# Reciprocal directly behind the normalisation, norm loads behind the reciprocals' spread, and most of the last projection moved up, in an attention and spectral-mixing block

### What does this kernel compute?

```
x = tokens                                        # (8, 512, 128)
h = rmsnorm(layernorm(x)) * norm_w
q, k, v = heads(h @ Wq), heads(h @ Wkv)           # 16 q heads, 8 kv heads, 64 each
q, k = l2norm(q) * (q_gamma + 1) * 8, l2norm(k) * (k_gamma + 1) * 8
sim = tanh(q @ k.T / 50) * 50 / 8;  attn = softmax(causal(sim))
x = x + layernorm(merge(attn @ v) @ Wout)
y = real(ifft(fft(layernorm(x)) @ W)) + bias
x = x + layernorm(y)
```

### What was edited?

On VectorE the reciprocal of pair i-1 is taken in stage i directly behind the normalisation, ahead of the first sums; before, it stood at the start of the stage after, behind those sums and the stage's layer-norm work. On the queue a load of norms waits until the spread of the reciprocals issued ahead of it has landed, and the residual and token loads come behind the first norm loads. In batch 7 the residual and its statistics move behind the reciprocal. In the tail three groups of transposes go, and the last projection is split: chunks 0 to 2 run ahead of the last weighing, chunk 3 behind it, all in a score buffer.

```diff
--- before.py
+++ after.py
@@ -278,28 +278,36 @@
                     sp.dma_start(scale[i % 2][h * DH:(h + 1) * DH, :, :].rearrange("p k n -> p (k n)"),
                                  rn_of[row:row + 1, :].broadcast_to([DH, 3 * N])).then_inc(scale_done[i % 2], 16)
 
+            def spread_landed(b, i):
+                wait(sp, spread_done, 32 * (PAIRS * b + i + 1))
+
             def iteration(b, par, post, late, prep, ahead):
                 p, nb = b - 1, b + 1
+                if post:
+                    store_den(p, 2)
+                    spread_den(p, 2)
+                store_norms(b, 1)
+                if post:
+                    spread_landed(p, 2)
+                spread_norms(b, 2)
                 if post:
                     load_residual(p)
                 if b <= B - 4:
                     load_tokens(b + 3, 1 - par)
                 if post:
-                    store_den(p, 2)
-                    spread_den(p, 2)
-                store_norms(b, 1)
-                spread_norms(b, 2)
-                if post:
                     store_den(p, 3)
                     spread_den(p, 3)
+                    spread_landed(p, 3)
                 spread_norms(b, 3)
                 store_den(b, 0)
                 spread_den(b, 0)
                 if prep:
                     store_norms(nb, 0)
+                    spread_landed(b, 0)
                     spread_norms(nb, 0)
                 store_den(b, 1)
                 spread_den(b, 1)
+                spread_landed(b, 1)
                 if prep:
                     spread_norms(nb, 1)
                 if late:
@@ -311,6 +319,7 @@
             load_tokens(2, 0)
             store_norms(0, 0)
             spread_norms(0, 0)
+            wait(sp, scale_done[0], 32)
             spread_norms(0, 1)
             batches(iteration)
             load_residual(B - 1)
@@ -491,7 +500,7 @@
 
                 wait(pe, tanh_done, UNITS * UN * B)
                 for _ in range(n):
-                    pe.transpose(score[0][:, 0, 0:P], ident[:], ident[:])
+                    pe.transpose(score[0][:, 0, 3 * P:], ident[:], ident[:])
 
             def last_fan(g):
 
@@ -502,13 +511,15 @@
                     mm = pe.matmul(score[1][:, g, t * P:(t + 1) * P], fan[:, g, t, :], rden[:], start=True, stop=True)
                 mm.then_inc(last_fanned, 1)
 
-            def last_project(half):
-                wait(pe, o_done, PAIRS * B)
-                for t in (2 * half, 2 * half + 1):
-                    for c in range(4):
-                        mm = pe.matmul(acc[:, half, (t % 2) * P:(t % 2 + 1) * P], oT[:, c, t * P:(t + 1) * P], w_out[:, c, :],
-                                       start=(c == 0), stop=(c == 3))
-                mm.then_inc(last_op, 1)
+            def last_project(chunks):
+                wait(pe, o_done, PAIRS * (B - 1) + max(chunks) + 1)
+                for half in range(2):
+                    for t in (2 * half, 2 * half + 1):
+                        for c in chunks:
+                            mm = pe.matmul(score[0][:, half, (t % 2) * P:(t % 2 + 1) * P], oT[:, c, t * P:(t + 1) * P],
+                                           w_out[:, c, :], start=(c == 0 and t % 2 == 0), stop=(c == 3 and t % 2 == 1))
+                    if 3 in chunks:
+                        mm.then_inc(last_op, 1)
 
             def last_mixing(half):
                 wait(pe, x1_done, T * (B - 1) + 2 * (half + 1))
@@ -519,7 +530,7 @@
                 wait(pe, *copied("last_x1T", half))
                 for n in range(2):
                     t = 2 * half + n
-                    mm = pe.matmul(score[0][:, half, n * P:(n + 1) * P], x1T[:, t * P:(t + 1) * P], mix[:],
+                    mm = pe.matmul(score[0][:, half, (n + 2) * P:(n + 3) * P], x1T[:, t * P:(t + 1) * P], mix[:],
                                    start=True, stop=True)
                 mm.then_inc(last_mix, 1)
 
@@ -606,15 +617,12 @@
             mixing(B - 2)
             last_warm(LAST_WARM)
             values(B - 1, UN - 2)
-            last_warm(LAST_WARM)
             denominators(B - 1, PAIRS - 1)
             values(B - 1, UN - 1)
-            last_warm(LAST_WARM)
             for g in range(G):
                 last_fan(g)
-            last_warm(LAST_WARM)
-            for half in range(2):
-                last_project(half)
+            last_project((0, 1, 2))
+            last_project((3,))
             for half in range(2):
                 last_mixing(half)
 
@@ -816,12 +824,17 @@
                         rstd(0, b + 2, EPS_RMS_LN)
                     if late and i == 2:
                         rstd(3, b - 2, EPS_LN)
-                    if post and i == 3:
+                    if i == 3:
+                        if not prep:
+                            rstd(1, p, EPS_LN)
+                        elif post:
+                            rstd(2, p, EPS_LN)
+                    mask(b, G * i)
+                    if i == 3 and not prep:
                         rstd(2, p, EPS_LN)
-                    mask(b, G * i)
                     if ahead and i == 1:
                         center_tokens(b + 2)
-                    if post and i == 2:
+                    if post and prep and i == 2:
                         rstd(1, p, EPS_LN)
 
             rstd(0, 0, EPS_RMS_LN)
@@ -1049,7 +1062,7 @@
                 wait(ve, r_loaded, 16 * B)
                 for n in range(2):
                     t = 2 * half + n
-                    ve.scalar_tensor_tensor(out=x1[(B - 1) % 2][:, t, :], in0=acc[:, half, n * P:(n + 1) * P],
+                    ve.scalar_tensor_tensor(out=x1[(B - 1) % 2][:, t, :], in0=score[0][:, half, n * P:(n + 1) * P],
                                             scalar=ln[1][3][:, t:t + 1], in1=xres[(B - 1) % 2][:, t, :], op0=ALU.mult,
                                             op1=ALU.add).then_inc(x1_done, 1)
 
@@ -1059,18 +1072,13 @@
                 wait(ve, res_free, 16 * B)
                 for n in range(2):
                     t = 2 * half + n
-                    ve.scalar_tensor_tensor(out=y[:, t, :], in0=score[0][:, half, n * P:(n + 1) * P],
+                    ve.scalar_tensor_tensor(out=y[:, t, :], in0=score[0][:, half, (n + 2) * P:(n + 3) * P],
                                             scalar=ln[2][3][:, t:t + 1], in1=bias_all[:], op0=ALU.mult,
                                             op1=ALU.add).then_inc(y_done, 1)
 
             def iteration(b, par, post, late, prep, ahead):
                 p, nb = b - 1, b + 1
                 for i in range(PAIRS):
-                    if prep or i == 0:
-                        if i >= 2:
-                            invert(b, i - 2)
-                        elif post:
-                            invert(p, i + 2)
                     if i == 0:
                         inverse_norms(b, 1)
                         if b == 0:
@@ -1081,7 +1089,7 @@
                     elif i == 2:
                         if prep:
                             inverse_norms(nb, 0)
-                    elif post:
+                    elif post and prep:
                         first_residual(p)
                         x1_stats(p)
                     if prep:
@@ -1102,10 +1110,18 @@
                             invert(b, i - 1)
                         else:
                             invert(p, PAIRS - 1)
+                        if i == 3:
+                            first_residual(p)
+                            x1_stats(p)
                     if i < 3:
                         normalize(b, i + 1)
                     elif prep:
                         normalize(nb, 0)
+                    if prep:
+                        if i >= 1:
+                            invert(b, i - 1)
+                        elif post:
+                            invert(p, PAIRS - 1)
                     sums(b, G * i)
                     if i == 0:
                         if b == 0:
@@ -1141,7 +1157,7 @@
             second_residual(B - 2)
             for half in range(2):
                 wait(ve, last_op, half + 1)
-                stats_half(1, half, lambda t: acc[:, half, (t % 2) * P:(t % 2 + 1) * P])
+                stats_half(1, half, lambda t: score[0][:, half, (t % 2) * P:(t % 2 + 1) * P])
             for half in range(2):
                 last_residual(half)
                 wait(ve, x1_done, T * (B - 1) + 2 * (half + 1))
```

### What did one profiled run look like?

One profiled execution on the slowest core, in us unless ns is written; L12 is line 12 of the kernel. 1 busy time (PEld: TensorE's weight loads), 2 busy tenths in 40 slices (PEclk: granted clock), 3 DMA queues, 4 the chain that ended last, 5 costly groups with the idle time before them and its releaser, 6 DMA issues.

```text
span 643.6 us, 12017 instructions
## 1 busy us (share of the span) xinstructions
PE 560.3 (87%) x4591; PEld 307.4 (48%) x4591; DVE 433.7 (67%) x1002; ACT 437.5 (68%) x452; POOL 218.7 (34%) x381
## 2 busy tenths in 40 slices
PE   6789889889899988989798998989889896899794
PEld 4344435346444544456254554545444552556463
DVE  2355747686675768667675985757676676778846
ACT  3578787657777775876768666877758767667610
POOL 2204421352223443343323632234423233225413
PEclk9898989989999998999899998999989998889898
DMA  5161352222533223333425124332233335151111
GB/s 151 46 143 34 91 119 72 71 57 75 115 92 87 81 60 101 85 78 91 125 70 107 33 74 115 91 87 71 57 99 81 80 91 115 46 135 47 57 43 33
DMA packets 35346, 53.20 MB, mean 83 GB/s; under 512 B 3281, under 2 KB 22874, under 8 KB 35290
## 3 DMA queue, kind: packets, MB, share of 16 engines
q1 hardware_dynamic: 35290, 52.45, 32.8%
HBM read 47.26 MB, written 5.18 MB: 81 GB/s over the span
## 4 chain that ended last, share of the span: by engine, by line
PE 30%; DVE 22%; DMA 18%; ACT 10%; POOL 6%; issue 5%; SPq 2%; DVEq 0%; POOLq 0%; ACTq 0%
DMA spread<-den_rows 15%; PE acc L408 10%; PE score L390 7%; POOL prob L805 6%; ACT prob L686 5%; PE bank L347 4%; PE bank L439 4%; DMA den_rows<-rden 4%; DVE p_sum L972 4%; ACT prob L680 3%; DVE p_sum L969 3%; DVE rden L980 3%; DVE og L999 2%; PE bank L429 2%; DVE raw L956 2%
## 5 line engine op out<-in xcount | busy, mean ns | idle before, releaser
L805 POOL TENSOR_SCALAR_AFFINE_SELECT prob<-prob 128x256 f32<-128x256 f32 x256 | 143.1, 593 | 350.5 <-ACT prob L686 350.5
L680 ACT ACTIVATE prob<-score 128x768 f32<-128x768 f32 (+1 forms) x192 | 163.3, 883 | 107.2 <-PE score L390 106.3
L408 PE MATMUL acc<-prob,vs 128*64 128x512 f32 (+3 forms) x1024 | 158.0, 464 | 39.2 <-DVE og L999 39.2
L390 PE MATMUL score<-raw 64*128 64x512 f32 (+3 forms) x1024 | 166.9, 455 | 3.4 <-ACT prob L680 2.6
L686 ACT ACTIVATE prob<-prob 128x2560 f32<-128x2560 f32 x64 | 150.0, 2344 | 1.0
L408 PEld LDWEIGHTS acc<-prob,vs 128*64 128x64 f32 x1024 | 72.3, 144 | 139.9 <-issue 71.0
L999 DVE TENSOR_TENSOR og<-acc,spread 128x512 f32<-128x512 f32 x64 | 41.3, 686 | 135.2 <-DMA spread<-den_rows 131.8
L347 PE MATMUL bank<-xT,w_c 128*128 128x512 f32 x192 | 97.7, 632 | 16.8 <-DVE rden L980 14.3
L390 PEld LDWEIGHTS score<-raw 64*128 64x128 f32 x1024 | 86.8, 188 | 49.5 <-issue 32.5
L635 ACT COPY raw<-bank 128x512 f32<-128x512 f32 x96 | 56.1, 586 | 37.2 <-PE bank L347 37.2
L969 DVE TENSOR_TENSOR p_sum<-prob 128x768 f32<-128x768 f32 x64 | 64.5, 1007 | 12.1 <-POOL prob L805 12.1
(11 more groups left out here) (113 smaller groups left out, 442.6 us busy)
## 6 DMA issues: line engine op xcount, KB each, us to landing
scale<-rn_rows SPq DMA_DIRECT2D x64, 384.0 KB, 5.5
spread<-den_rows SPq DMA_DIRECT2D x62, 256.0 KB, 4.4
xin<-in_L_attn_tokens_dram SPq DMA_DIRECT2D x8, 256.0 KB, 5.8
xres<-in_L_attn_tokens_dram SPq DMA_DIRECT2D x8, 256.0 KB, 8.5
den_rows<-rden SPq DMA_DIRECT2D x31, 64.0 KB, 1.6
out_dram<-res SPq DMA_DIRECT2D x7, 256.0 KB, 8.3
rn_rows<-rn SPq DMA_DIRECT2D x16, 64.0 KB
prob<-in_L_attn_Wkv_dram SPq DMA_DIRECT2D x2, 256.0 KB, 3.8
```

The costliest lines, as they stand in the source:

```text
L390: mm = pe.matmul(s[:, h, at:at + N - j * P], kq[rows, 0, j * P:(j + 1) * P], kq[rows, 1 + g, j * P:N], start=True, stop=True)
L408: mm = pe.matmul(acc[h * DH:(h + 1) * DH, g, j * P:N], vs[j][b % V_BUFS][:, head * DH:(head + 1) * DH], prob[q % P_BUFS][:, P_AT[j][h]:P_A ...
L680: act.activation(prob[q % P_BUFS][:, at:at + 2 * w].rearrange("p (g n) -> p g n", g=2), score[(UNITS * k + u) % 2][:, :, 0:w], ACT.Tanh).t ...
L805: gp.affine_select(out=blk, in_=blk, compare_op=ALU.is_ge, fill=0.0, base=0, pattern=[[0, 2], [1, P]], channel_multiplier=-1).then_inc(mas ...
```

### How fast was the old version?

| | before |
|---|---|
| median of 3 runs | 648.05 us |
| the profiled execution, its span | 646.58 us, 643.6 us |
| mean granted TensorE clock | 0.965 of full |
| busy: PE, DVE, ACT, POOL | 560.3, 433.7, 437.5, 218.7 us |
| VectorE idle until the spread has landed (DVE og L999 <- DMA spread) | 131.8 us in 29 places |
| from issue to landing, median: spread (256 KB), scale (384 KB) | 4.4 us, 5.5 us |
| chain that ended last: PE, DVE, DMA, ACT | 30, 22, 18, 10% |

### Did it help?

The kernel now needs 7.5% less time.

The changed kernel takes 598.12 us (median of 4 runs, 597.37 to 599.93), the kernel before 647.08 us in the same comparison (4 runs, 644.41 to 648.26). The ratio is 0.9253, with a 95% interval of 0.9214 to 0.9292: 7.5% faster, 604 us was forecast. The profiled execution took 599.93 us, of which the span is 597.9 us.

The account below looks back on a forecast made before the run. The body was taken as bound by TensorE, busy 87% of the span and idling mostly for the denominators' loop. From 648 us, 36 us for the body and 8 for the tail were taken off: 604 us, range 588 to 626.

Parts of the forecast that it names:

- The loop of the denominators bounds the body, and the early reciprocal shortens it: Body: TensorE idles mostly for denominator matmuls, reciprocal, store, spread, weighing, values; the change takes VectorE work out of this loop.
- Directly behind the normalisation the reciprocal runs 2 to 3 us sooner: Body stages: the reciprocal, moved ahead of a sum wanted much later, would run about 2 to 3 us sooner.
- the prediction's 39.2 us: Body: TensorE's idle time for the weighing in the kernel before, part of the 53.5 us counted as recoverable.
- Held-back norm loads may give the spread another microsecond: Queue in the body: norm loads, with slack of most of a stage, are delayed; the spread may gain another microsecond.
- Two thirds of the 53.5 us of idle time come back, 36 us: Body: about two thirds of TensorE's 53.5 us idle for weighing and bank returns, 36 us.
- the most that the body can give: Body: upper limit of the gain, 53.5 us, from TensorE's idle 39.2 us for the weighing and 14.3 us for the bank.
- The 14.3 us that TensorE waited for the bank: Body: TensorE's idle time for the bank that the reciprocal frees, 14.3 us, counted within the 53.5 us.
- the stages with the Newton chain gain least: Body stages with the Newton chain: expected to gain least of the 36 us; no separate size given.
- The tail gives 7.7 us, since its denominators wait no longer behind the residual, groups of transposes go, and the projection runs in part ahead: Tail: 3.3 us from earlier denominators, 1.5 and 1.3 us from dropped warm-ups, about 1.6 us from the split projection; 7.7 us.
- 3.3 forecast: Tail: the last batch's denominators no longer wait 3.81 us behind the residual and its statistics, worth 3.3 us.
- 1.6 forecast: End of the tail: three quarters of the last projection's 3.84 us run while VectorE weighs, about 1.6 us.
- VectorE, standing for TensorE, makes sums, chain and weighing late: 655 us: Rival: in about 28 stages VectorE work runs 0.5 us late each, tail gain lost, 655 us; chance of slower 0.03.

### Why was the prediction right, and where two of its terms were not?

**Main cause.** Before the change, TensorE stood idle because the weighing of one pair, which frees the accumulators for the next pair's values, came too late. Two things made it late, in about equal parts, and the change took both away: the reciprocal stood behind sums and layer-norm work, and norm loads ran beside the spread of the reciprocals. TensorE's wait for the weighing fell from 39.2 to 11.5 us, and its busy time fell as well, since behind some of the longer waits it had worked at half the clock. With the reciprocal alone put back the kernel took 613.05 us, with the queue alone put back 613.22 us, with the tail alone put back 608.37 us, against 598.12 us with all and 647.08 us with none. These costs, 14.6, 13.8 and 10.1 us, add up to 38.5 us of the 49. The rest shows only when reciprocal and queue are both missing: either part alone, by the same ratios and if the tail's 10 us are taken as they are, is worth about 24 us, both together 38.

The profiles say what the two parts share. The idle time of TensorE nearly adds up: 15.7 us more with the reciprocal late, 12.2 us more with the old queue, and 30.0 us more when both are missing (the kernel before against the one with only the tail put back). Its busy time does not: 2.9 us less with the reciprocal late, the same with the old queue, and 7.2 us more when both are missing. So either part alone brings back the clock in full, and the second one adds only its idle time.

**"The loop of the denominators bounds the body, and the early reciprocal shortens it": right.** The time from the end of the denominators to the reciprocal fell from 2.9 us to nothing in a stage compared in both traces, the values' wait for the weighing in the whole kernel from 39.2 to 11.5 us. That the way through DRAM counts even where the bank is freed early was shown by holding back the store of an early reciprocal: 669.23 us, with a bank wait of only 10.8 us. The bank has the smaller part: with the reciprocal alone put back, 4.4 of the 15.7 us that TensorE idled more were for it, and 12.3 for the weighing.

**"Directly behind the normalisation the reciprocal runs 2 to 3 us sooner": right for the reciprocal, but the time does not follow it in every stage.** In the stage that also has the output projection, with the reciprocal put back, the values waited for nothing even with the reciprocal 3.6 us late, since TensorE had 3.7 us of other matmuls to run. VectorE's idle time for the spread was 111.2 us with the late reciprocal and 37.0 us with the early one, 74 us apart, while the kernel's time differed by 14.6 us. Idle time of VectorE was the wrong column to read here; TensorE's wait for the weighing was the right one, and the prediction's 39.2 us were read there.

**"Held-back norm loads may give the spread another microsecond": right in size per stage, but named as a supplement, while it is half of the cause.** The spread took 5.2 us with the wait, and was used 6.7 us after its issue beside a norm load. The queue waited in two stages of a batch, 14 times. With the new order of the loads and only the waits left out the kernel took 609.79 us, which is a cost of 11.7 us; with the waits kept and the old order it took 599.3 us. It is the waits, not the order. The Trainium skill says in "DMA: Bandwidth & Descriptors", section "Issuing engines are not separate DMA queues", that DMAs run on the same 16 engines and interleave whoever starts them. A spread that is slower beside a norm load issued 1.7 us behind it is in keeping with that; here one queue issued both, and no run has loads from different engines.

**"Two thirds of the 53.5 us of idle time come back, 36 us": the sum was right, two terms were not, and they cancelled.** Ahead of the output projection of batch 6 the kernel became 37.9 us shorter, near the forecast 36. But only 29.2 us of it are idle time; 8.7 us are shorter busy time of TensorE, which the sum did not have. That the total came out so close is in part luck. For the same reason the 53.5 us were not "the most that the body can give".

The 14.3 us that TensorE waited for the bank hardly came back: 11.1 us of waiting for a bank are left. In the stage of pair 2 the wait only changed hands. The kernel before, TensorE waiting for the reciprocal:

```profile
365.52 2.98 PE L347 MATMUL bank<-xT,w_c 128*128 128x512 f32 x6 [1.34 <-DVE rden L980]
```

The changed kernel's timeline, TensorE waiting for the copy ahead of the Newton chain, and what VectorE did before that copy:

```profile
339.46 1.12 PE L356 MATMUL bank<-xT,w_c 128*128 128x512 f32 x2
...
342.92 1.99 PE L356 MATMUL bank<-xT,w_c 128*128 128x512 f32 x4 [2.34 <-DVE ssg L943]
```

```profile
337.45 1.01 DVE L982 TENSOR_TENSOR p_sum<-prob 128x768 f32<-128x768 f32 x1
...
339.80 1.57 DVE L1039 SCALAR_TENSOR_TENSOR res<-res,ln,bias_all 128x128 f32<-128x128 f32 x4
341.40 0.87 DVE L918 BATCH_NORM_STATS2 ln<-res 128x6 f32<-128x128 f32 x4
...
342.61 0.26 DVE L943 TENSOR_SCALAR ssg<-bank 128x128 f32<-128x128 f32 x1
```

The other bank holds the squares' sums, and its copy stands behind the same sums and layer-norm work behind which the reciprocal stood. TensorE waits 2.34 us for it, where it had waited 1.34 us for the reciprocal. The forecast had the stages with the Newton chain gain least; that the bank wait of this one would grow, by 1.0 us, was not foreseen.

What made up for it was not in the sum at all: the clock. In the kernel before, the granted clock in stretches around the 2.89 us of idle time (busy time of each engine, then granted clock, DMA share and GB/s):

```profile
391.00:393.80 2.80, 0.00 (x0) 0.00 (x0) 0.72 (x2) 2.80 (x4) 0.00 (x0) 0.94 0.96 239
393.80:395.30 1.50, 1.47 (x4) 0.53 (x6) 1.47 (x3) 1.38 (x1) 0.05 (x1) 0.50 0.98 219
395.30:396.80 1.50, 1.50 (x6) 0.47 (x4) 1.44 (x2) 0.00 (x0) 1.50 (x2) 0.50 0.84 247
396.80:398.30 1.50, 1.50 (x14) 0.79 (x12) 1.49 (x3) 0.00 (x0) 1.50 (x3) 0.97 0.02 7
```

Behind the idle stretch the granted clock is 0.50 for 3 us, 1.2 GHz instead of 2.4, and 32 value matmuls take 6.02 us instead of 4.53. All value matmuls together took 158.0 us before, and 145.5 us in the changed kernel, whose longest such wait is 1.5 us: 12.5 us back. Not all of it is gain: in two batches of the changed kernel the clock falls behind the wait for the Newton chain's copy instead, and the projections pay. Here it is 0.50 from 274.3 to 275.8 us, and the same matmuls take 1.99 and 3.81 us in the batch shown above:

```profile
272.28 2.83 PE L356 MATMUL bank<-xT,w_c 128*128 128x512 f32 x4 [2.30 <-DVE ssg L943]
274.90 4.59 PE L448 MATMUL bank<-w_out,late 128*128 128x128 f32 x32
```

All matmuls ahead of the output projection of batch 6 together took 8.7 us less. The 12.5 us belong to both parts, as either alone brings them: 145.1 us with the late reciprocal, 145.6 us with the old queue. With the reciprocals' store held back, where the longest wait was 4.6 us, they took 168.3 us. The Trainium skill describes this in "TensorE: Matmul & The Clock Gate", section "HAM oscillation — how this bites in real kernels": waits for a DMA between groups of matmuls let the clock fall, and the next group pays; the trace agrees at the wait of 2.89 us, though not at every wait of this length (see the last section).

**The tail gives 7.7 us, since its denominators wait no longer behind the residual, groups of transposes go, and the projection runs in part ahead: right.** The two traces show 7.8 us between the output projection of batch 6 and the end; with the tail alone put back the kernel lost 10.1 us, by the ratios, and 8.5 us by the spans. By pieces: 3.2 us up to the denominators of pair 2 (3.3 forecast), from there to the last sum of the weighed values 3.3 us (2.8 forecast), and behind it 1.3 us (1.6 forecast), as far as the rows show because the residual of batch 6 (1.14 us) stands between that sum and the statistics, and the clock fell at the very end.

**The rival, "VectorE, standing for TensorE, makes sums, chain and weighing late: 655 us": did not come.** VectorE does stand in front of the reciprocal, 68.1 us in 30 places, but in time that it had been idle for the spread before; its whole busy time is 72% of the span.

### What carries over to other kernels?

Look for the loop that frees what the bounding engine needs next (here accumulators, through reciprocal, DRAM and weighing), and put each step of it directly behind its input, ahead of work that is wanted later; then let the transfer in that loop run alone, by holding back loads that have slack. Read the gain from the waits of the bounding engine, stage by stage, and not from the idle time of the engine that serves the loop: 74 us less of the latter were worth 14.6 us. Two cures for one wait do not add up where each alone keeps the clock up: either of the two here was worth about 24 us alone, and about 14 us beside the other. And before counting a wait as gone, ask what stands next in line for the same bank.

### What did the runs show of the hardware?

An idle stretch of TensorE can cost half as much again as it lasts: 2.89 us of waiting were followed by 32 matmuls that took 1.49 us longer, at a granted clock of 0.50. In the changed kernel waits of 2.30 and 2.21 us were followed by slower projections, and one of 2.34 us was not. A wait of 2.77 us in the kernel with the store held back was followed by none (4.53 us for the same 32), so that such a price comes at some waits and not at others of about the same length.

At the end of the changed kernel, where the transposes are gone and TensorE has little to do, the clock also falls (the changed kernel's last mixing, stretches as above):

```profile
587.00:590.00 3.00, 0.63 (x3) 0.40 (x4) 2.46 (x14) 0.37 (x1) 1.97 (x5) 1.00 0.30 87
590.00:592.00 2.00, 1.54 (x10) 1.30 (x9) 1.86 (x9) 0.37 (x1) 1.57 (x3) 0.68 0.00 0
592.00:594.00 2.00, 0.42 (x2) 0.12 (x1) 1.67 (x9) 0.00 (x0) 0.90 (x3) 0.50 0.02 4
```

The second mixing's 4 matmuls take 1.22 us there and the first one's 0.71 us, so this costs about half a microsecond.

A transfer that is already under way is slowed by one issued behind it on the same queue: two spreads of 256 KB landed in 5.2 us with nothing issued behind them, and were used 6.7 us after their issue with two norm loads of 384 KB issued 1.7 us behind them.
